# End of the second layer: an order, banks and buffers of its own for the last batch's feed-forward part

## The edit

The two rounds after the last heads are replaced, on ScalarE, VectorE and TensorE, by a written-out order. The last batch's post jobs lie in several banks that the heads have left. Its four base groups go to banks 0 to 3, follow the router product on TensorE, and their results get eight buffers in the memory of prob. Its expert products alternate between banks 6 and 7, and its down products are added up chunk by chunk in banks 4 and 5 between the expert products, two chunks behind. The last expert and down jobs of the batch before are spread between the post jobs.

The diff without the small additions of a bank argument r to consume and masked, which do the same jobs in the bank given:

```diff
+    base_ready, base_done = sem("last_base_ready"), sem("last_base_done")
+    lora_ready, lora_taken, down_ready = sem("last_lora_ready"), sem("last_lora_taken"), sem("last_down_ready")
+    base_last = prob.rearrange("p b s -> p (b s)").rearrange("p (c s) -> p c s", c=FC)
+    POST_LAST = {"rT": bank[5], "bc0": bank[5], "bc1": bank[0], "bc2": bank[1], "bc3": bank[4], "wo0": bank[5],
+                 "wo1": bank[2], "x3T": bank[3], "rl": bank[4], "laT": bank[5]}
+    LORA_LAST, DOWN_LAST = bank[6:8], bank[4:6]
...
-        batch(B, True, True, False, heads=False)
-        batch(B + 1, True, False, False, heads=False)
+        def result(g):
+            act.wait_ge(out_ready, B * NP1 + g - NP1 + 1)
+            act.copy(oT[:, g, :], O_BANK[:, 0:S]).then_inc(out_taken, 1)
+        ffn, post = fam["ffn"], fam["post"]
+        result(NP1 - 2)
+        for job in ("lora1", "base1", "lora2"):
+            consume(ffn, job, B - 2)
+        result(NP1 - 1)
+        for job in ("lora3", "base2", "lora4", "lora5", "base3", "lora6"):
+            consume(ffn, job, B - 2)
+        consume(post, "x3T", B - 1, POST_LAST["x3T"])
+        consume(ffn, "lora7", B - 2)
+        consume(post, "rl", B - 1, POST_LAST["rl"])
+        for g in range(FC // 2):
+            act.wait_ge(base_ready, g + 1)
+            for i in range(2):
+                c = 2 * g + i
+                ins = act.activation(base_last[:, c, :], bank[g][:, i * S:i * S + S], ACT.Identity, bias=bi[:, c:c + 1])
+            ins.then_inc(base_done, 1)
+        consume(post, "laT", B - 1, POST_LAST["laT"])
+        for c in range(FC):
+            act.wait_ge(pre_ready, (B - 1) * FC + c + 1)
+            act.activation(pre[:, c % 2, 1, :], pre[:, c % 2, 1, :], ACT.Relu).then_inc(relu_ready, 1)
...
-        batch(B, True, True, False, heads=False)
-        batch(B + 1, True, False, False, heads=False)
+        def keep(h):
+            dve.wait_ge(pT_ready, (B - 1) * NH + h + 1)
+            dve.wait_ge(out_ready, (B - 1) * NP1 + h // G1 - 1)
+            dve.tensor_copy(pT[:, h % NPT1, :], T_BANK[:]).then_inc(pT_taken, 1)
+        ffn, post = fam["ffn"], fam["post"]
+        last = lambda job: consume(post, job, B - 1, POST_LAST[job])
+        keep(NH - 2)
+        dve.wait_ge(probs_ready, B * NH)
+        invert(1)
+        keep(NH - 1)
+        consume(ffn, "lora1", B - 2)
+        last("rT")
+        consume(ffn, "lora2", B - 2)
+        for j in range(4):
+            last(f"bc{j}")
+        consume(ffn, "lora3", B - 2)
+        consume(ffn, "lora4", B - 2)
+        last("wo0")
+        last("wo1")
+        consume(ffn, "lora5", B - 2)
+        normalise3(B - 1)
+        consume(ffn, "lora6", B - 2)
+        last("x3T")
+        consume(ffn, "lora7", B - 2)
+        add_relus(FC - 1, B - 2)
+        last("rl")
+        choose_first(B - 1)
+        choose_second()
+        masked(B - 1, POST_LAST["rl"])
+        consume(ffn, "down0", B - 2)
+        consume(ffn, "down1", B - 2)
+        dve.wait_ge(final_ready, B - 1)
+        step.done(dve.tensor_copy(gate[:], r1[:, 5, :]))
+        last("laT")
+        for c in range(FC):
+            if c % 2 == 0:
+                dve.wait_ge(base_done, c // 2 + 1)
+            if c >= 2:
+                dve.wait_ge(h_ready, (B - 1) * FC + c - 1)
+            dve.wait_ge(lora_ready, c + 1)
+            dve.tensor_tensor(pre[:, c % 2], LORA_LAST[c % 2].rearrange("p (e s) -> p e s", e=2),
+                              base_last[:, c, :].unsqueeze(1).broadcast_to([P, 2, S]), ALU.add).then_inc(lora_taken, 1)
+            dve.wait_ge(lora_taken, c + 1)
+            dve.sem_inc(pre_ready, 1)
+            if c >= 1:
+                add_relus(c - 1, B - 1)
+        add_relus(FC - 1, B - 1)
+        dve.wait_ge(h_ready, B * FC)
+        dve.wait_ge(skip_ready, B)
+        dve.wait_ge(down_ready, 1)
+        for t in range(TT):
+            step.done(dve.tensor_tensor(pre[:, t, 0, :], DOWN_LAST[t][:, 0:D], crow3[:], ALU.add))
+            ins = dve.scalar_tensor_tensor(out=ob[:, t, :], in0=pre[:, t, 0, :], scalar=gate[:, t:t + 1],
+                                           in1=ob[:, t, :], op0=ALU.mult, op1=ALU.add)
+        ins.then_inc(final_ready, 1)
...
-        def fill(f, job, bt):
-            r = f.bank(job)
-            f.wait_free(pe, job, bt)
+        def fill(f, job, bt, r=None, free=True):
+            r = f.bank(job) if r is None else r
+            if free:
+                f.wait_free(pe, job, bt)
...
-        batch(B, True, True, False, heads=False)
-        batch(B + 1, True, False, False, heads=False)
+        ffn, post = fam["ffn"], fam["post"]
+        last = lambda job, free: fill(post, job, B - 1, POST_LAST[job], free)
+        pe.wait_ge(probs_ready, B * NH - 1)
+        turn(B, 0)
+        values(B, 0)
+        pe.wait_ge(probs_ready, B * NH)
+        turn(B, 1)
+        fill(ffn, "lora1", B - 2)
+        fill(ffn, "base1", B - 2)
+        last("rT", True)
+        fill(ffn, "lora2", B - 2)
+        values(B, 2)
+        for j in range(4):
+            last(f"bc{j}", j == 0)
+        for job in ("lora3", "base2", "lora4"):
+            fill(ffn, job, B - 2)
+        last("wo0", True)
+        last("wo1", False)
+        for job in ("lora5", "base3", "lora6"):
+            fill(ffn, job, B - 2)
+        last("x3T", False)
+        fill(ffn, "lora7", B - 2)
+        fill(ffn, "down0", B - 2)
+        last("rl", True)
+        def last_base(g):
+            if g == 2:
+                post.wait_taken(pe, "wo1", B - 1)
+            for i in range(2):
+                o = (2 * g + i) * P
+                ins = product(bank[g][:, i * S:i * S + S], [(wis, (d, slice(o, o + P)), x3T, (d,)) for d in range(DC)])
+            ins.then_inc(base_ready, 1)
+        def last_lora(c):
+            if c >= 2:
+                pe.wait_ge(lora_taken, c - 1)
+            else:
+                ffn.wait_taken(pe, f"down{c}", B - 2)
+            product(LORA_LAST[c % 2].rearrange("p (e s) -> p e s", e=2),
+                    [(lBs, (slice(c * P, c * P + P),), amT, ())]).then_inc(lora_ready, 1)
+        def last_down(c):
+            pe.wait_ge(h_ready, (B - 1) * FC + c + 1)
+            for t in range(TT):
+                ins = mm(DOWN_LAST[t][:, 0:D], hT[:, c, t * P:t * P + P], wd[:, c, :], start=c == 0, stop=c == FC - 1)
+            return ins
+        last_base(0)
+        last_base(1)
+        fill(ffn, "down1", B - 2)
+        last_base(2)
+        last_base(3)
+        last("laT", False)
+        post.wait_taken(pe, "laT", B - 1)
+        for c in range(FC):
+            last_lora(c)
+            if c >= 2:
+                last_down(c - 2)
+        last_down(FC - 2)
+        last_down(FC - 1).then_inc(down_ready, 1)
```

More of the change, by code:

```diff
@@ L1375, in _, with consume @@
                 act.sem_inc(k, 1)
-        def consume(f, job, bt):
-            r = f.bank(job)
+        def consume(f, job, bt, r=None):
+            r = f.bank(job) if r is None else r
             if job[0:2] in ("xT", "x3", "qk", "la", "ba"):
@@ L1551, in choose_second, with masked @@
             step.done(dve.tensor_scalar(r1[:, 5, :], r1[:, 2, :], gates[:, 3:4], None, ALU.mult))
-        def masked(bt):
-            r = fam["post"].bank("rl")[:, 0:TT * LG].rearrange("p (t e) -> p t e", t=TT)
+        def masked(bt, r=None):
+            r = fam["post"].bank("rl") if r is None else r
+            r = r[:, 0:TT * LG].rearrange("p (t e) -> p t e", t=TT)
             for c in range(2):
```

## What the kernel has to compute

```python
def _L1_ffn_ref(hidden_states, wi, bi, wo, bo, lora_A, lora_B, gate_w, gate_b):
    B, S, D_MODEL, D_FF, E, R, TOP_K = (4, 512, 256, 1024, 8, 16, 2)
    logits = jnp.einsum('bsd,ed->bse', hidden_states, gate_w) + gate_b
    scores = jax.nn.softmax(logits, axis=-1)
    top_v, top_i = jax.lax.top_k(scores, TOP_K)
    val_sum = top_v.sum(axis=-1)
    out = jnp.zeros_like(hidden_states)
    for e in range(E):
        count = (top_i == e).sum(axis=-1).astype(hidden_states.dtype)
        gate = count * val_sum
        inter = jnp.einsum('bsd,fd->bsf', hidden_states, wi) + bi + jnp.einsum('bsr,fr->bsf', jnp.einsum('bsd,rd->bsr', hidden_states, lora_A[e]), lora_B[e])
        h = jax.nn.relu(inter)
        expert_out = jnp.einsum('bsf,df->bsd', h, wo) + bo
        out = out + gate[..., None] * expert_out
    return out
...
x = x + jnp.tanh(g_xattn[1]) * _L1_xattn_ref(_layernorm(x, axis=-1), ctx_1024, L1_xattn_Wq, L1_xattn_Wkv, L1_xattn_Wo, L1_xattn_bo)
x = x + jnp.tanh(g_ffn[1]) * _L1_ffn_ref(_layernorm(x, axis=-1), ...)
```

## Baseline

| what | value |
|---|---|
| time, median of 3 runs (range) | 1174.2 us (1173.53 to 1175.45) |
| the profiled execution: its time, its span | 1175.77 us, 1173.9 us |
| TensorE busy (matmuls) | 1050.2 us, 89% of the span |
| VectorE, ScalarE busy | 678.2 us (58%), 494.6 us (42%) |
| mean granted TensorE clock | 0.958 |

### Its profile

How to read it: one execution, slowest core, us unless ns; L and a number is a source line. 1 busy time by engine, 2 the same in 40 slices (tenths; PEclk the granted TensorE clock), 3 DMA queues, 4 the chain that set the end, 5 groups by cost and what they waited for, 6 DMA issues and landing times. The chain is left out here.

```text
span 1173.9 us, 23583 instructions
## 1 busy us (share of the span) xinstructions
PE 1050.2 (89%) x7574; PEld 787.2 (67%) x7575; DVE 678.2 (58%) x1584; ACT 494.6 (42%) x1649; POOL 196.5 (17%) x252
## 2 busy tenths in 40 slices
PE   3699999972899999992899999999999999999987
PEld 2466666651566666662677788787887878878765
DVE  2356777764122222225667786777867778676653
ACT  1477878850222222223553543434434344343312
POOL 4114455534000000006311000011000110000000
PEclk9799999995899999995999999999999999999998
DMA  8700000002311111116000000001000010000000
GB/s 276 289 11 28 27 27 27 27 19 74 116 45 47 47 45 45 45 36 224 1 29 1 28 1 12 25 0 36 0 10 26 0 36 0 9 1 1 10 9 10
DMA packets 38770, 49.84 MB, mean 42 GB/s; under 512 B 6432, under 2 KB 33440, under 8 KB 38720
## 3 DMA queue, kind: packets, MB, share of 16 engines
q1 hardware_dynamic: 34352, 40.28, 10.3%
q0 software_dynamic: 3120, 8.52, 2.2%
q10 hardware_dynamic: 1248, 0.40, 0.1%
HBM read 36.60 MB, written 12.58 MB: 42 GB/s over the span
## 5 line engine op out<-in xcount | busy, mean ns | idle before, releaser
L1438 ACT ACTIVATE prob<-heads_bank,nmax 128x256 f32<-128x256 f32 x256 | 119.6, 476 | 142.5 <-DVE nmax L1682 142.5
L1118 PE MATMUL heads_bank<-w_up,xgT 128*128 x236 | 110.5, 605 | 0.8 <-ACT xgT L1064 0.8
L1091 DVE TENSOR_TENSOR hh<-heads_bank,sg 128x512 f32<-128x512 f32 x39 | 27.0, 692 | 140.8 <-ACT sg L1070 140.8
L523 ACT ACTIVATE prob<-heads_bank,nmax 128x128 f32<-128x128 f32 (+1 forms) x256 | 104.8, 436 | 4.1 <-DVE nmax L716 3.2
L1688 DVE COPY wv<-heads_bank 128x512 f32<-128x512 f32 x128 | 87.6, 684 | 9.5 <-PE heads_bank L1827 8.4
L1682 DVE TENSOR_REDUCE nmax<-heads_bank 128x2 f32<-128x512 f32 x128 | 82.0, 682 | 18.1 <-PE heads_bank L1838 16.5
L1827 PE MATMUL heads_bank<-ident,prob 128*128 128x128 f32 x512 | 84.1, 287 | 3.2 <-DVE wv L1688 3.1
L1827 PEld LDWEIGHTS heads_bank<-ident,prob 128*128 128x128 f32 x512 | 53.8, 141 | 36.8 <-issue 20.0
L1118 PEld LDWEIGHTS heads_bank<-w_up,xgT 128*128 128x128 f32 x236 | 44.3, 195 | 49.7 <-issue 49.7
L1130 PE MATMUL bank<-w_dn,hT 128*128 x312 | 73.9, 380 | 0.9 <-DVE hT L1098 0.9
L1851 PE MATMUL heads_bank<-wv,V 128*64 128x256 f32 x512 | 69.4, 392 | 0.0
(11 more groups left out here) (299 smaller groups left out, 2689.7 us busy)
## 6 DMA issues: line engine op xcount, KB each, us to landing
w_up<-w_upT SPq DMA_DIRECT2D x8, 1024.0 KB, 14.1
xg<-rows_in SPq DMA_DIRECT2D x39, 128.0 KB, 2.0
rows_out<-yy SPq DMA_DIRECT2D x39, 128.0 KB, 1.7
w_dn<-w_downT SPq DMA_DIRECT2D x8, 512.0 KB, 12.2
cT<-ctxT SPq DMA_DIRECT2D x8, 256.0 KB, 2.8
cT_raw<-ctxT SPq DMA_DIRECT2D x8, 256.0 KB, 2.7
out<-ob SPq DMA_DIRECT2D x8, 256.0 KB, 2.2
x_all<-x SPq DMA_DIRECT2D x1, 1792.0 KB, 10.7
```

The lines of the kernel that those rows point to most:

```text
L523: return act.activation(prob[:, 2 * (p % 2) + i, c0:c1], S_BANK[2 * (p % 2) + i][:, c0:c1], ACT.Exp, bias=nmax[:, p % 2, t, i:i + 1], accu ...
L1118: ins = pe.matmul(o[:], xgT[:, u, c * P:c * P + P], w_up[:, bass.ds(e * (DC * 2 * HID) + (c * 2 * HID + half * HID), HID)], start=c == 0, ...
L1438: ins = act.activation(prob[:, s % 4, t * S:t * S + S], S_BANK[s % 2][:, t * S:t * S + S], ACT.Exp, bias=nmax[:, s % 4, t:t + 1], accum_ou ...
```

## On the chip

New time over old: 0.9958, so close to no change.

The changed kernel takes 1169.21 us (median of 5 runs, 1168.6 to 1170.04) against 1173.85 us of the kernel before (5 runs, 1173.53 to 1175.45). The ratio is 0.9958 with a 95% interval of 0.9947 to 0.997: 4.6 us faster. The prediction was 1168.2, between 1164.5 and 1172.0. The profiled execution of the changed kernel took 1169.63 us (span 1167.9 us), that of the kernel before 1175.77 us, 1.9 us above its median. So the two traces lie some 6 us apart, at the far end of the interval.

The account below looks back on a forecast made before the run. VectorE was to bound the last chunk loop, with TensorE's own jobs setting the transposes ahead of it. From 1174.2 us, minus 9.7 for the end, plus 1.2 for order and 2.5 for slow spells: 1168.2, range 1164.5 to 1172.0.

Parts of the forecast that it names:

- Base products out of the loop, so that VectorE sets the pace at 1.40 us a chunk: Last batch's chunk loop: base products done beforehand, VectorE bounds it; first product, eight chunks and last relu about 12.4 us.
- The chunk's down products: Behind the last hidden chunk: only the last chunk's down products remain, 0.6 us, instead of a 7.16 us block.
- The wait for the choice: Ahead of the masked rows' transposes: TensorE's 2.65 us wait gives way to its own jobs, transposes put at 1145.5.
- The stall ahead of the router: First down part of the batch before, ahead of the router product, waits for its last hidden chunk: about 3 us idle.
- The low clock: TensorE at the end: idle times lower the clock again, 2.5 us charged for two slow spells.
- The second spell: One of two slow spells expected after TensorE's idle times, charged 2.5 us together.
- The loop and its end: From the masked rows' transposes to the final sums: 27.1 us before, about 17.4 after, 9.7 less.
- the order ahead of the transposes: Router product, four base groups and the other down part precede the masked rows' transposes on TensorE: 1.2 us lost.
- a clock that stays low up to the end: From the router stall on: TensorE work costs about 8 us more, chunk loop 4 more, about 1177; slower given 0.05.

## Review

### Why the time came out as predicted, and which steps did not

The kernel went from 1173.85 to 1169.21 us; 1168.2 had been predicted. The main cause is that TensorE, which works off one fixed list of products at the end, waits less in two places: it was idle for 9.83 us up to its last product, and is now for 6.43.

The first is the loop over the last batch's eight hidden chunks, where that batch's own down products now stand between the expert products. Runs show this one: with the down products put back behind the loop, and all else changed, the kernel took 1173.03 us. It is not the whole gain: the down products by chunks, put alone into the kernel before, gave 1172.07 us.

The second is the choice of the experts. Before, VectorE did the final sums of a down part of the batch before in the middle of the choice, and waited for that part and for a base group. The choice took 8.60 us, TensorE, which had just these two jobs for the time, waited 2.65 us for it, and the clock was 0.73 from 1140 to 1150 us. Now the choice runs in one piece, in 4.99 us. With three of the four base groups put back into the loop TensorE has the same two jobs as before, waits 0.14 us ahead of the masked rows' transposes, and the kernel took 1167.73 us. So VectorE's order is enough to end this wait. In the changed kernel the other base groups fill the time as well: a choice interrupted as before would have ended there at some 1146.8 us by an estimate (that down part is done at 1143.32 us, and the sums and the second choice took 3.5 us in the kernel before, without the wait for the base group), 0.8 us behind the transposes' start at 1146.03. VectorE's order was not changed alone, so its own share of the gain is not shown.

Where the down part of the batch before lies on TensorE was tried. Moved ahead of the router product, in the kernel with three base groups in the loop, it made 1173.43 us of 1167.73. The traces show why: the router product, and with it the choice and the first expert product, came 3.45 us later, by the moved job's length, and slow products behind a wait of 3.61 us cost 1.26 us more.

From the first expert product behind the last heads to VectorE's last sum, the time fell from 64.69 to 58.83 us. Half of what TensorE gained is waits (3.40 us less idle), half is its clock (granted 0.92 before, 0.97 after; the same 268 recorded matmuls take 53.88 and 50.48 us).

- **Base products out of the loop, so that VectorE sets the pace at 1.40 us a chunk: this step failed.** VectorE does not set the pace. The trace has about 1.6 us a chunk, 0.70 for an expert product and 0.86 to 1.00 for the chunk's down products, all on TensorE. From the first expert product to the last relu 12.4 us were forecast and 13.34 measured; the loop took 11.64 us when the down products were put behind it. And the base products' place is worth nothing: with groups 1 to 3 back in the loop the kernel took 1167.73 us. The time of the choice was already filled by one base group and the other down part; what is added there only makes TensorE come later to the masked rows' transposes, 39.54 instead of 35.55 us into the stretch, 4 us after these rows are ready (1141.99 and 1146.03 us).
- **The chunk's down products: mis-sized.** 0.6 us was charged for the last chunk's. Eight chunks took 7.16 us in one block, which is 0.9 each, and two chunks were still to do behind VectorE's last but one relu: 2.01 us. From the transposes of the masked rows to the last sum the step was to fall from 27.1 to 17.4 us, by 9.7; it fell to 1165.32 - 1146.03 = 19.3, by 7.8.
- **The wait for the choice: gone, as the forecast needs.** It let TensorE's own jobs set the start of the transposes of the masked rows, and they do. It gave no reason why the choice would be done in time; the trace shows it done at 1141.99 us, as it runs in one piece.
- **The stall ahead of the router: right.** About 3 us of wait for the last hidden chunk of the batch before were forecast, and 2.68 were measured. With the router product moved into the wait the stretch up to the last sum was 1.3 us shorter.
- **The low clock: half right.** Two slow spells for 2.5 us were charged. One came, behind the stall: a down part of 5.38 instead of 3.45 us, 1.9 us. With the wait filled by products that nobody reads the part took 3.69 us. The page "TensorE: Matmul & The Clock Gate" of the Trainium skill (section "HAM oscillation — how this bites in real kernels") describes a kernel whose waits throttle the array's clock again, so that the next products start slow, and advises an order that keeps it busy. This case agrees for the wait of 2.68 us, with 5.38 against 3.69 us; but behind waits of 1.77 and 2.30 us the granted clock was 1.00. The second spell, ahead of the loop, did not come: the clock is 1.00 from 1140 us to the end.
- **Where the two misses meet.** The loop and its end gained 1.9 us less than forecast. The part ahead of it lost 1.7 us at the transposes (1144.32 to 1146.03), where 1.2 for the order and 2.5 for slow spells had been charged, so 2.0 us less. The slow down part alone cost 1.9 us, so the order ahead of the transposes lost nothing. The two misses cancel: the stretch is 5.9 us shorter on a forecast of 6.0. That the sum comes out so close is luck. The median moved by 4.6 us, as the profiled execution of the kernel before was slower than its median.

That the change would be lost to a clock that stays low up to the end, at 1177 us, was the strongest way to the other side. It did not come: the clock was back at 1.00 from 1140 us on. The low clock did cost time in two of the runs. With the down products put behind the loop they took 8.88 us at 0.81, against 7.16 at 1.00 in the kernel before. With the down part moved ahead of the router product the first two chunks' expert products took 2.93 us at 0.51, against 1.67.

Three things stay open: why the clock fell behind some waits and not behind longer ones, how much VectorE's order in the choice is worth by itself, and how much of the 4.6 us belongs to the separate banks of the attention output. The last two were not tried alone.

### What to carry to other kernels

At the end of a kernel, list the waits of the engine that has the most work left and the jobs that nothing there depends on. Keep each such job for a wait, and put it behind the work that the wait hangs on: a down part of 3.45 us ahead of the router product instead of behind it cost 4.7 us. Look also at the list of the engine that is waited for. Here VectorE's choice took 8.60 us with other work in the middle and 4.99 without. A job put into a time that is already filled buys nothing, as the base products did. Price a loop on every engine with all that is put into it. And allow for a wait on TensorE to be paid twice, once by its length and once by slow products behind it: behind the wait of 2.68 us these cost 1.7 us, behind those of 1.77 and 2.30 us nothing.

### What the hardware showed that was not expected

- The clock does not follow the length of the last wait. With the router product moved ahead of the down part there is a wait of 1.01 us, 1.7 us of router product, and then the down part at 0.68. But the changed kernel waits 1.77 us ahead of the expert products, and 2.30 us with the base products in the loop, and the products behind these waits run at 1.00.
- The same block of work behind much the same wait can run at either clock. In the kernel before, TensorE waited 2.4 us ahead of the closing down products (32 recorded matmuls), and they took 7.16 us at 1.00. With the down products put behind the changed kernel's loop, TensorE waited 2.67 us ahead of them, and they took 8.88 us at 0.81. In the loop ahead of that wait TensorE was busy for 7.32 of 11.64 us, all at 1.00.
